# Context rows of a cross attention: split into high and low parts where they are normalised, then turned by one single-pass product per tile

## The diff under test

The normalised rows are also written, tile by tile, as a high part rounded to float32r and the low rest, side by side in `ys` (128 columns, low first). `ys` lies in the buffer `KS`, which the second attention fills later. One single-pass product per tile with a float32r identity of 126 columns turns both parts at once: low into partitions 0 to 63, high into 64 to 127. ScalarE copies all of it to `YH`, VectorE the high half to `YLM`. The factor `lny_g` is now in the queries: `Q` holds their high part in both halves, `QM` their low part in 64 to 127, and GpSimd's copies into `QM` are gone. GpSimd's scaling of the second batch comes behind the two layer norms. TensorE's third query group goes ahead of the third block of first maxima, and the first maxima wait for ScalarE's query part in place of VectorE's.

```diff
@@ Background
+    def turned(self, rows, bank):
+        return self.K.ps[rows, bank, :].rearrange("p (j t) -> p j t", j=4)[:, :, 0:TT]
...
-                pe.wait_ge(self.y_scaled[i // NKC], 1)
+                pe.wait_ge(self.y_low[i // NKC], 1)
+                pe.wait_ge(self.ident_ready, 1)
                 for j in range(4):
-                    for r in (slice(0, 64), slice(64, 128)):
-                        last = nc.tensor.matmul(ps[r, bank, TT * j:TT * j + TT], self.K.ytw[:, 4 * i + j, :],
-                                                self.K.ident[0:TT, 0:TT], start=True, stop=True, skip_group_check=True)
+                    last = nc.tensor.matmul(ps[:, bank, 128 * j:128 * j + TT + 1], self.K.ys[:, 4 * i + j, :],
+                                            self.K.ident_r[:, :], start=True, stop=True, skip_group_check=True)
...
-                ins = nc.scalar.mul(K.YH[:, KC * i:KC * i + KC], ps[:, bank, 0:KC], self.lny_g)
+                ins = nc.scalar.copy(by_tile(K.YH[:, KC * i:KC * i + KC]), self.turned(slice(0, 128), bank))
...
-            ins = nc.vector.scalar_tensor_tensor(K.YLM[64:128, cols], ps[64:128, bank, 0:KC], self.lny_g[64:128, :],
-                                                 K.YH[64:128, cols].bitcast(F32), ALU.mult, ALU.subtract)
-            ins.then_inc(self.low_done, 1)
+            nc.vector.tensor_copy(by_tile(K.YLM[64:128, cols]), self.turned(slice(64, 128), bank)).then_inc(self.low_done, 1)
...
+    def split(self, eng, wait_ge, u):
+        K, tiles = self.K, slice(NTT * u, NTT * u + NTT)
+        low, high = K.ys[:, tiles, 0:CTX_C], K.ys[:, tiles, CTX_C:2 * CTX_C]
+        rstd = self.batch(self.stat[0:TT, 2, :], u)
+        eng.tensor_tensor(high, self.batch(self.y, u), along(rstd, CTX_C), ALU.mult).then_inc(self.y_high[u], 1)
+        wait_ge(self.y_scaled[u], 1)
+        wait_ge(self.y_high[u], 1)
+        eng.tensor_tensor(low, self.batch(K.ytw, u), high.bitcast(F32), ALU.subtract).then_inc(self.y_low[u], 1)
+
+    def pool_ident(self, pool, loaded):
+        pool.wait_ge(*loaded)
+        self.K.nc.gpsimd.tensor_copy(self.K.ident_r[:, :], self.K.ident[0:TT, 0:TT + 1]).then_inc(self.ident_ready, 1)
...
     def dve_scale(self, dve, u):
         dve.wait_ge(self.rstd_ready, u + 1)
         self.scale(self.K.nc.vector, u)
+        self.split(self.K.nc.vector, dve.wait_ge, u)
 
     def pool_scale(self, pool, u):
         pool.wait_ge(self.rstd_ready, u + 1)
         self.scale(self.K.nc.gpsimd, u)
+        self.split(self.K.nc.gpsimd, pool.wait_ge, u)
@@ FoldedLayer
         for u in range(NB):
-            nc.scalar.copy(self.by_head(K.Q, every, c, u), self.q_psum(every, c, u)).then_inc(self.qh_done, 1)
+            nc.scalar.mul(self.by_head(K.Q, every, c, u), self.q_psum(every, c, u), self.lny_g).then_inc(self.qh_done, 1)
 
     def dve_queries(self, dve, c):
-        nc, K, low = self.K.nc, self.K, slice(0, 64)
+        nc, K, low = self.K.nc, self.K, slice(64, 128)
 
         dve.wait_ge(self.qh_done, NB * (c + 1))
         for u in range(NB):
-            q = self.by_head(K.Q, low, c, u)
-            nc.vector.tensor_tensor(q, self.q_psum(low, c, u), q.bitcast(F32), ALU.subtract).then_inc(self.ql_done, 1)
-
-    def pool_queries(self, pool):
...
+            nc.vector.scalar_tensor_tensor(self.by_head(K.QM, low, c, u), self.q_psum(low, c, u), self.lny_g[low, :],
+                                           self.by_head(K.Q, low, c, u).bitcast(F32), ALU.mult, ALU.subtract
+                                           ).then_inc(self.ql_done, 1)
...
-        return [(self.ql_done, NB * (b // 2) + 1 if w == 0 else NB * HEADS // 4)] + [self.high_ready] * self.unit(w)[0]
+        return [(self.qh_done, NB * (b // 2) + 1) if w == 0 else (self.ql_done, NB * HEADS // 4)] + [self.high_ready] * self.unit(w)[0]
 
     def scores_ready(self, w):
         if w == 0:
-            return [(self.qm_done, 2 * NB)] + self.filled
-        return [(self.qm_done, NB * HEADS // 4)] + [self.low_ready] * self.unit(w)[0]
+            return [(self.ql_done, 2 * NB)] + self.filled
+        return [(self.ql_done, NB * HEADS // 4)] + [self.low_ready] * self.unit(w)[0]
@@ build
+    K.ident_r = sb("ident_r", [TT, TT + 1], F32R)
+    K.ys = flat(K.KS)[0:TT, 0:NB * NTT * 2 * CTX_C].rearrange("p (t c) -> p t c", t=NB * NTT)
@@ sync
             sp.wait_ge(bg.split_low, 1)
+            sp.wait_ge(bg.mm_done, n_y)
@@ gpsimd
             sa.pool(pool, sa_cleared)
+            bg.pool_ident(pool, (consts_loaded, 16))
             bg.pool_centre(pool)
...
             bg.pool_rstd(pool, 1)
-            bg.pool_scale(pool, 1)
             ln2.pool(pool)
             ln_x2.pool(pool)
-            xl0.pool_queries(pool)
+            bg.pool_scale(pool, 1)
             xl0.pool_ones(pool, 0)
...
             for g in range(4):
+                if g == 0:
+                    pool.wait_ge(bg.mm_done, n_y)
@@ tensor
             xa0.pe_first_max(pe, 0)
             xa0.pe_first_max(pe, 1)
-
-            pe.wait_ge(xl0.ql_done, 2 * NB)
+            xl0.pe_queries(pe, 2)
             xa0.pe_first_max(pe, 2)
-            xl0.pe_queries(pe, 2)
             xl0.pe_queries(pe, 3)
             xa0.pe_first_max(pe, 3)
```

More of the change, by code:

```diff
@@ L139, in along, with by_tile @@
     return v.unsqueeze(2).broadcast_to([v.shape[0], v.shape[1], n])
+def by_tile(v):
+    return v.rearrange("p (j t) -> p j t", t=TT)
 class LayerNorm:
@@ L477, in __init__ @@
         self.y_scaled = [s(f"bg_y_scaled_{u}") for u in range(NB)]
+        self.ident_ready = s("bg_ident_ready")
+        self.y_high, self.y_low = ([s(f"bg_y_{part}_{u}") for u in range(NB)] for part in ("high", "low"))
         self.split_high, self.split_low = s("bg_split_high"), s("bg_split_low")
@@ L879, in __init__ @@
     def __init__(self, K, WQT, WKM, w_loaded, xT, x_ready, wv, wv_last, wv_loaded, lny_g, lny_g_last, lny_b, oT, m_done, filled,
-                 high_ready, low_ready, turned):
-        self.wv_last, self.lny_g_last, self.turned = wv_last, lny_g_last, turned
+                 high_ready, low_ready, split_done):
+        self.wv_last, self.lny_g_last, self.split_done = wv_last, lny_g_last, split_done
         self.filled, self.high_ready, self.low_ready = filled, high_ready, low_ready
@@ L889, in __init__ @@
         self.wv_ready, self.ones_ready = s("fold_wv_ready"), s("fold_ones_ready")
-        self.q_done, self.qh_done, self.qm_done, self.ql_done = s("fold_q_done"), s("fold_qh"), s("fold_qm"), s("fold_ql")
+        self.q_done, self.qh_done, self.ql_done = s("fold_q_done"), s("fold_qh"), s("fold_ql")
         self.o_done, self.o_copied, self.finished = s("xa0_o_done"), s("xa0_o_copied"), s("xa0_finished")
@@ L927, in pool_ones @@
     def pool_ones(self, pool, u):
-        pool.wait_ge(*self.turned[u])
+        pool.wait_ge(*self.split_done[u])
         self.K.nc.gpsimd.memset(self.K.ytw[:, NTT * u:NTT * u + NTT, CTX_C - 1:CTX_C], 1.0).then_inc(self.ones_ready, 1)
@@ L1488, in build @@
                       oT[:, :, :], m_done, [(ylm_filled, 1), (qm_cleared, 1)], (bg.high_done, n_y), (bg.low_done, bg.lows[n_y]),
-                      [(bg.mm_done, bg.after("y", NKC)), (bg.mm_done, bg.after("y", 2 * NKC))])
+                      [(ready, 1) for ready in bg.y_low])
     xa0 = CrossAttention(K, "xa0", 32 ** -0.5, xl0, bg, ((0, 2, 0), (1, 1, 0), (1, 1, 1)))
@@ L1628, in _ @@
             xl0.pe_queries(pe, 1)
-            pe.wait_ge(bg.high_done, n_keys + NKC + 0)
+            pe.wait_ge(bg.high_done, n_keys + NKC)
             pe.wait_ge(bg.low_done, bg.lows[n_keys + NKC])
```

## The computation

```python
def _mha(x, y, wq, wk, wv, ..., lnx_g, lnx_b, lny_g, lny_b, ...):   # x: 56 rows of 128, y: 1500 rows of 64, per batch
    xn = _ln(x, lnx_g, lnx_b)
    yn = _ln(y, lny_g, lny_b)
    q = jnp.einsum('bsc,hcd->bhsd', xn, wq)                          # 16 heads, d = 32
    k = jnp.einsum('btc,hcd->bhtd', yn, wk)
    v = jnp.einsum('btc,hcd->bhtd', yn, wv)
    a = jax.nn.softmax(jnp.einsum('bhsd,bhtd->bhst', q, k) * D ** (-0.5), axis=-1)
    o = jnp.einsum('bhst,bhtd->bhsd', a, v)
    ...
```

## Where the time went without the edit

| what | us |
|---|---|
| median of 3 runs | 211.71 (211.56 to 212.34) |
| the profiled execution's own time | 212.55 |
| its span (slowest core) | 210.7 |
| spans of the 8 cores | 207.6 to 210.7 |
| PE busy | 198.2 (94%) |
| DVE busy | 111.0 (53%) |
| ACT busy | 114.9 (55%) |
| POOL busy | 54.3 (26%) |

### Profiler output for the unedited kernel

One profiled execution on the slowest core, in us unless ns is written; L12 is line 12 of the kernel. 1 busy time (PEld: TensorE's weight loads), 2 busy tenths in 40 slices (PEclk: granted clock), 3 DMA queues, 4 the chain that ended last, 5 costly groups with the idle time before them and its releaser, 6 DMA issues.

```text
span 210.7 us, 4444 instructions; the slowest of 8 cores (207.6 to 210.7 us)
## 1 busy us (share of the span) xinstructions
PE 198.2 (94%) x1795; PEld 155.2 (74%) x1795; DVE 111.0 (53%) x240; ACT 114.9 (55%) x281; POOL 54.3 (26%) x57
## 2 busy tenths in 40 slices
PE   8688799979999999999999999999999998999995
PEld 8673656958766564664569999899887886779995
DVE  4265842698847675641023253339797986013411
ACT  2136559615767655576352266631377787761762
POOL 5604584212029997000001130015000000102100
PEclk9999999999999999999999999999999999999999
DMA  6999353000000099993991000089500000000000
GB/s 145 217 286 327 131 206 71 2 0 5 0 0 3 0 219 191 228 201 88 345 336 71 5 0 0 3 303 283 215 0 3 0 3 2 3 3 0 3 0 11
DMA packets 3603, 20.60 MB, mean 98 GB/s; under 512 B 545, under 2 KB 1045, under 8 KB 2431
## 3 DMA queue, kind: packets, MB, share of 16 engines
q1 hardware_dynamic: 3583, 20.32, 34.8%
HBM read 15.65 MB, written 0.06 MB: 75 GB/s over the span
## 4 chain that ended last, share of the span: by engine, by line
PE 79%; DMA 7%; DVE 6%; ACT 2%; issue 2%; SPq 2%; POOL 0%; DVEq 0%
PE ps L1017 9%; PE ps L117 9%; DMA rows<-in_rows 7%; PE ps L669 7%; PE ps L1303 7%; PE ps L1294 7%; PE ps L1010 6%; PE ps L1011 5%; PE ps L1217 5%; PE ps L1203 4%; PE ps L526 3%; PE ps L241 3%; DVE xa_MP L810 2%; PE ps L519 2%; PE ps L650 2%
## 5 line engine op out<-in xcount | busy, mean ns | idle before, releaser
L777 ACT ACTIVATE arena<-ps 125x448 f32<-125x448 f32 x96 | 47.9, 544 | 21.2 <-PE ps L1011 13.1
L810 DVE TENSOR_REDUCE xa_MP<-ps 112x1 f32<-112x500 f32 x72 | 44.8, 674 | 13.9 <-PE ps L669 13.5
L117 PE MATMUL ps<-minus_half 128*128 128x128 f32 x230 | 32.5, 291 | 0.9 <-POOL euler L1559 0.9
L117 PEld LDWEIGHTS ps<-minus_half 128*128 128x128 f32 x230 | 30.4, 206 | 3.1 <-issue 2.0
L1330 ACT ACTIVATE arena<-ps,consts 128x112 f32<-128x112 f32 x64 | 17.2, 360 | 11.8 <-PE ps L1303 11.8
L185 POOL TENSOR_TENSOR ln_rstd<-ln_var,minus_half 112x1 f32<-112x1 f32 x9 | 5.0, 556 | 63.9 <-DVE ln_var L169 63.9
L1017 PE MATMUL ps<-arena,ytw 125*64 125x448 f32 x96 | 20.6, 551 | 0.0
L1203 PE MATMUL ps<-Q,KS 128*125 128x224 f32 x96 | 18.3, 285 | 1.2 <-ACT Q L762 0.8
L1203 PEld LDWEIGHTS ps<-Q,KS 128*125 128x125 f32 x96 | 15.6, 186 | 5.2 <-issue 1.8
L1010 PE MATMUL ps<-Q,YH 128*125 128x448 f32 x48 | 18.8, 391 | 0.0
L1011 PE MATMUL ps<-QM,YLM 128*125 128x448 f32 x48 | 17.5, 365 | 0.0
(11 more groups left out here) (175 smaller groups left out, 291.4 us busy)
## 6 DMA issues: line engine op xcount, KB each, us to landing
W<-in_w SPq DMA_DIRECT2D x4, 2048.0 KB
KS<-W SPq DMA_DIRECT2D x12, 375.0 KB, 6.8
V<-in_fold SPq DMA_DIRECT2D x1, 1280.0 KB, 17.2
arena<-in_a SPq DMA_DIRECT2D x2, 512.0 KB, 13.1
arena<-in_a SPq DMA_DIRECT2D x1, 1024.0 KB, 6.0
arena<-in_a SPq DMA_DIRECT2D x3, 256.0 KB, 10.6
arena<-in_ctxT SPq DMA_DIRECT2D x1, 750.0 KB, 14.0
arena<-in_ctx SPq DMA_DIRECT2D x1, 672.0 KB
```

The source lines that it names most:

```text
L117: self.nc.tensor.matmul(self.ps[:, bank, 0:128], some, some, start=True, stop=True, skip_group_check=True)
L777: nc.scalar.activation(K.PT[:, st % 2, i, :], K.ps[0:TT, self.SCORE_BANKS[n % len(self.SCORE_BANKS)], 0:UC], ACT.Exp, scale=self.scale).th ...
L810: nc.vector.tensor_reduce(K.xa_MP[0:BR, i:i + 1], K.ps[0:BR, self.MAX_BANKS[n % len(self.MAX_BANKS)], 0:KC], axis=AX.X, op=ALU.max).then_i ...
```

## Measured

Slower: a run takes 1.5% more time than it did.

| | before | after |
|---|---|---|
| median, us | 211.87 (211.56 to 212.34, 4 runs) | 215.17 (214.34 to 215.55, 4 runs) |
| ratio | | 1.015, 95% interval 1.0116 to 1.0185 |
| span of the profiled execution, us | 210.7 | 213.4 |
| spans of the 8 cores, us | 207.6 to 210.7 | 210.2 to 213.4 |

The time rose by 3.3 us; a fall of 2.1 us had been forecast. Two strips of the page after (slices of 5.3 us; granted clock in tenths of full speed) show where to look: two slices at 6, at 37 to 48 us, where the strip before has 9.

What follows compares the result with a forecast made beforehand. TensorE was taken to wait in turn for ScalarE and VectorE up to the first attention's steps and to bound inside them. Gains of 0.86 + 0.2 + 1.1, about 2.1 us of 211.7, gave 209.6 us (208.7 to 210.9).

Steps and rivals of the forecast that it cites:

- Single-pass jobs at 0.4 us each: Turning of context rows on TensorE: a job of four single-pass products takes 0.4 us; three before the attention 1.2, not 2.7.
- the case in which loads hold each product to 0.19 us: TensorE's turning jobs: 128-column weight loads make a job cost 0.76 us, and the time is about 211 us.
- The transpose of `ln_x2`'s rows waits for `XA`, ready 0.35 us after it starts: 0.86 us gained.: Before the first attention: the transpose starts at 38.34 us (37.99 + 0.35) rather than at 39.20, 0.86 us gained.
- GpSimd's half starts near 38 us and ends long before it is needed: GpSimd's half of the split: starts near 38 us, ends long before it is needed near 54 us.
- the way to slower: GpSimd's passes at 38 to 43 us double VectorE's splits and query parts: 3.6 us added, 213.2 us; slower 0.04.
- turns into a wait: TensorE before the transpose: the turning jobs' saving beyond 0.86 us becomes waiting for VectorE's normalised rows.
- The split is free for VectorE before the layer norm `ln2`: Two more VectorE passes of 0.95 us end near 33.4 us, inside 3.37 us idle before 34.81: no cost.
- The query copies do the same amount of work: Query copies in the attention: same amount of work as before, score products keep their shapes; no term in the sum.
- 0.2 us from the new order of the queries: Third query group ahead of the third block maximum closes most of the 0.27 us gap before the fourth: 0.2 us.
- 1.1 us inside the attention's steps, the middle job's saving being lost in a wait ahead of the last: Three jobs of 1.00 to 1.07 us become 0.4 to 0.45 us; two of three count: 1.1 us gained.

## Afterwards

### Why the prediction was wrong

The prediction gave 209.6 us (208.7 to 210.9), a gain of 2.1 us; measured were 215.17 against 211.87 us, a loss of 3.3.

The main cause is that GpSimd's passes over the second batch of context rows, now three and moved behind the layer norms, start with `XA`, VectorE's write of the normalised rows of the layer norm `ln_x2`, and shut it out: 2.91 us in place of 0.35, on all 8 cores. TensorE, whose turning jobs had become short, idled 3.19 us waiting for it, and its granted clock fell from 1.00 to 0.50, so that on the slowest core the fillers and query products behind it took 1.31 and 3.40 us, not 0.68 and 1.91. With GpSimd held back by one wait until `XA` was written, and nothing else changed, the kernel took 210.62 us, 4.5 us less and 0.5% under the kernel before. With the block kept and TensorE fed 13 filler products through it the clock stayed at 1.00 and the kernel took 212.9 us. So the block costs about 2.3 us and the fall of the clock that it sets off another 2.3.

Step by step:

- *Single-pass jobs at 0.4 us each.* Right for five of the six. They stand at 0.40 us in the chain for 1.00 before, the last, begun after a wait, at 0.63 for 1.07, and the three ahead of the layer norm ended at 37.40 us on the slowest core (37.7 forecast). The price came from 0.44 us for two score products of 224 columns and one of 500, which alone does not hold a product of 224 to 0.11 us; that the product of 500 starts 0.21 us after the two of 224 does. The weight loads of these products take 191 ns each in the trace, yet the products start every 0.10 us, so the case in which loads hold each product to 0.19 us did not come.
- *The transpose of `ln_x2`'s rows waits for `XA`, ready 0.35 us after it starts: 0.86 us gained.* This is the step that failed: `XA` took 2.91 us. The 0.35 us was read from a profile in which GpSimd did nothing at that moment, and taken over into an order in which it starts a pass 0.07 us earlier. With the wait put in, the transpose came 0.40 us behind `XA`'s start instead of 1.15: 0.75 us gained, near the forecast.
- *GpSimd's half starts near 38 us and ends long before it is needed.* True of its result (ready at 42.4 us, wanted at 58.8 us) and beside the point: it was what it ran next to that cost time. The sentence on the way to slower did name GpSimd's passes, but against the splits and query parts from 38 us on, as a slowing to double, and with a chance of 4%. The casts from PSUM beside the third pass took 0.64 us each; the operation hit was the one before them, in full.
- *The rest of the saving "turns into a wait".* The prediction counted the 0.6 us between the end of the turning jobs and `XA` as lost gain only. That size is harmless (0.62 us left the clock at 1.00), but 3.19 us was not.
- *The split is free for VectorE before the layer norm `ln2`.* Right: three passes of 0.95 us ended at 33.0 us and VectorE still idled 1.44 us.
- *The query copies do the same amount of work.* A miss of size. With the norm's factor in them ScalarE's parts take 444 ns, not 350, and VectorE's 456, not 372. From ScalarE's first part to the first maximum it is 2.57 us with the wait put in, 2.13 before: 0.44 us given back.
- *0.2 us from the new order of the queries.* Not there. The four block maxima do run without the gap of 0.27 us, but the slower low parts behind them take 1.57 us, not 1.26; the stretch from the first maximum to the steps went from 8.76 to 8.84 us.
- *1.1 us inside the attention's steps, the middle job's saving being lost in a wait ahead of the last.* Somewhat more: that wait grew from 0.52 to 0.80 us only, which takes back half of the middle job's 0.60. From TensorE's first product of the steps to the end of the third job 10.17 us became 8.80, and from VectorE's first maximum there to the end 158.6 became 157.1.

Without the block the sum by the traces is 0.3 us up to the first maximum, 1.5 in the steps, less 0.1 between them: 1.7 us, where 2.1 was forecast. The kernel with the wait measured 0.5% under the kernel before (interval 0.3% to 0.8%, which is 0.6 to 1.8 us). How much of that can be relied on is less sure: with four filler products besides, which the traces price at 0.1 us, it took 211.43 us, 0.1% under the kernel before with an interval that includes none.

The Trainium skill, page "SBUF — State Buffer", section "Who interferes with whom", states the rule that would have given the sign: GpSimd shares a pair of SBUF ports with VectorE; an instruction of VectorE's in a two-port mode, which `tensor_scalar` can enter, contends with GpSimd, one with two inputs in SBUF contends with a GpSimd instruction that reads SBUF, and the one that comes second is blocked in full. The runs agree: 2.91 us for the `TENSOR_SCALAR`, 2.98 us for the form with two SBUF inputs, and no delay for casts that read PSUM alone.

What is shown is that GpSimd's passes hold up `XA`, in both forms that were tried; that it is the ports that do it, and that the `TENSOR_SCALAR` ran in a two-port mode, no run shows: it is taken from the page. A full-precision pass is enough: in the kernel before, GpSimd's single scaling pass moved to the same place stretched `XA` to 1.49 us and cost 0.5%. The place before was no better for the new work: with GpSimd's passes put back ahead of the layer norms, the rest of the change kept, the kernel took 216.21 us, since ln2 then waited 2.60 us for GpSimd's reciprocal deviation (0.48 us with the wait put in) and TensorE's clock fell again.

### What to carry to other kernels

When work on GpSimd is moved or lengthened, list what VectorE does with all its data in SBUF in that stretch and take each such operation on the critical path as held until GpSimd pauses, not as slowed; a duration read from a quiet moment doesn't carry over. One wait that puts GpSimd behind the short critical operation turned 215.2 into 210.6 us here. When TensorE's work ahead of a wait becomes cheap, price what is left of idle time by what it does to the clock too: 0.6 us was free, 3.2 us cost as much again in the clock as in the wait on the slowest core, and 2.75 us, in the kernel with the passes put back ahead of the layer norms, lowered it too; between 0.6 and 2.75 us nothing was run.

### What the runs showed of the hardware

- VectorE was not let in between two GpSimd passes that follow each other without a wait: it was held through both (2.91 us for an operation of 0.35), and freed where GpSimd paused 0.14 us for its own results.
- With both engines on long passes over SBUF each took longer: GpSimd 1.79 and 2.18 us for 1.47, VectorE 2.04 for 0.96. In the middle of such a GpSimd pass a `TENSOR_SCALAR` of one column was not held up (0.15 us), nor was an operation with one tensor in PSUM and one in SBUF (0.34 us).
- TensorE's clock could fall after the idle time as well as in it: with the same 3.19 us of idle time on every core, one fell while idle, another over 1 us after work had begun again, and the distance from `XA` to the first maximum was 8.75 to 9.83 us by core.
- A float32r product with 128 weight columns and 126 moving ones starts every 0.10 us (four in 0.40); the eight full-precision products with 64 weight columns that did the same job took 1.00 us.
- A factor from a column of SBUF makes ScalarE's 128x224 part out of PSUM 94 ns longer than a copy (444 to 350), for the same elements.
